# Unpacking packed edge counts on other engines, and routing one-hots built by broadcast operations

**Trace summary.** The page is one execution under the profiler, slowest core; times in us unless marked ns, Lnnn a source line. Parts: engine busy times, 40 slices in busy tenths (PEclk is TensorE's granted clock), DMA queues, the critical chain, the costliest instruction groups (busy, mean ns, idle before and its releaser), DMA issues.

```text
span 702.6 us, 10909 instructions
## 1 busy us (share of the span) xinstructions
PE 610.7 (87%) x3673; PEld 514.3 (73%) x3673; DVE 399.8 (57%) x997; ACT 254.1 (36%) x452; POOL 137.7 (20%) x210
## 2 busy tenths in 40 slices
PE   3979747799979997999897999990998888999996
PEld 3938736469966996699656999990466666799995
DVE  5968697874447444766564221217448249557763
ACT  0031100576637663666211233220101600365572
POOL 2040361130000000011103555531101003112100
PEclk9989967999999998999996999996899999799999
DMA  7400000112000600010611999936000001012201
GB/s 204 150 15 0 0 1 0 45 48 73 1 1 5 189 0 0 1 61 1 223 39 46 280 355 360 339 120 178 1 0 1 0 1 45 1 48 88 90 0 36
DMA packets 42055, 53.52 MB, mean 76 GB/s; under 512 B 6693, under 2 KB 32754, under 8 KB 41897
## 3 DMA queue, kind: packets, MB, share of 16 engines
q1 hardware_dynamic: 39362, 46.45, 20.9%
q0 software_dynamic: 2400, 6.56, 2.9%
q10 hardware_dynamic: 260, 0.09, 0.1%
HBM read 48.53 MB, written 4.56 MB: 76 GB/s over the span
## 4 chain that ended last, share of the span: by engine, by line
PE 56%; issue 19%; DVE 16%; ACT 4%; DMA 2%; POOL 2%; POOLq 0%; DVEq 0%; SPq 0%; ACTq 0%
PE ps L1723 8%; PE ps L1327 7%; PE ps L1580 7%; PE ps L1589 6%; PE ps L1736 4%; PE ps L1320 4%; PE ps L1631 3%; PE ps L1471 3%; PE ps L1313 2%; PE ps L1516 2%; PE ps L1460 2%; POOL gneg L447 1%; DVE oh_src L757 1%; PE ps L1431 1%; PE ps L1302 1%
## 5 line engine op out<-in xcount | busy, mean ns | idle before, releaser
L1327 PE MATMUL ps<-oh_src,oh_dst 125*125 125x314 bf16 x425 | 64.8, 317 | 25.5 <-DVE oh_dst L759 25.5
L1327 PEld LDWEIGHTS ps<-oh_src,oh_dst 125*125 125x125 bf16 x425 | 60.8, 147 | 29.4 <-DVE oh_dst L759 14.7
L926 DVE CUSTOM_DVE_ANT_0 big<-ps,logc 125x628 f32<-125x628 f32 x60 | 48.7, 811 | 54.1 <-PE ps L1450 51.7
L1471 PE MATMUL ps<-vs,big 125*125 125x64 f32 x600 | 72.1, 267 | 0.0
L1471 PEld LDWEIGHTS ps<-vs,big 125*125 125x125 f32 x600 | 71.9, 188 | 0.0
L584 ACT ACTIVATE big<-big,gneg 125x628 f32<-125x628 f32 x60 | 49.2, 820 | 53.2 <-POOL gneg L447 53.2
L622 ACT ACTIVATE big<-ps,b_moe 128x128 f32<-128x128 f32 x100 | 28.6, 369 | 76.2 <-PE ps L1580 76.2
L1091 DVE COPY big<-ps 128x256 f32<-128x256 f32 x25 | 10.6, 424 | 71.6 <-PE ps L1589 44.1
L1460 PE MATMUL ps<-ident,big 125*125 125x125 f32 x300 | 45.8, 283 | 4.8 <-ACT big L591 4.5
L1516 PE MATMUL ps<-w_g,ident 128*128 128x512 f32 x50 | 30.9, 757 | 19.6 <-DVE ve_lny L708 15.9
L447 POOL TENSOR_TENSOR gneg<-gmax,minus_one 125x1 f32<-125x1 f32 x60 | 13.7, 229 | 154.7 <-DVE gmax L926 154.7
(11 more groups left out here) (351 smaller groups left out, 1217.2 us busy)
## 6 DMA issues: line engine op xcount, KB each, us to landing
ring<-in_moe_w SPq DMA_DIRECT2D x18, 512.0 KB, 5.6
spare<-in_moe_w SPq DMA_DIRECT2D x16, 512.0 KB, 6.1
ring<-in_ffn_w SPq DMA_DIRECT2D x24, 256.0 KB, 3.2
gw<-in_moe_w SPq DMA_DIRECT2D x8, 512.0 KB, 5.5
gw<-in_gw SPq DMA_DIRECT2D x3, 1024.0 KB
rows<-in_rows SPq DMA_DIRECT2D x1, 2375.0 KB
logc<-in_moe_w SPq DMA_DIRECT2D x4, 512.0 KB, 5.7
big<-in_moe_w SPq DMA_DIRECT2D x4, 512.0 KB, 6.1
```

Source lines behind the costliest of these rows:

```text
L926: dve.tensor_tensor_reduce(out=halves(probs[n % 3]), in0=pair(2 * (n % 2), TP), in1=halves(logc[:, n % NT, :]), scale=0.125, scalar=-3.0e3 ...
L1327: ins = mm(ps[0:TP, t, 0:HALF], oh_dst[:, u, t * TP:(t + 1) * TP], oh_src[:, u, 0:HALF], start=first, stop=last, skip_group_check=not (fir ...
L1471: last = mm(ps[0:TP, 6 + h % 2, t * 64:(t + 1) * 64], probs_T[n % 2][:, s, :], vs[:, s, h * 64:(h + 1) * 64], start=(s == 0), stop=(s == N ...
```

**Timings so far.**

| what | value |
|---|---|
| times of three runs | 700.1, 703.49, 704.62 us (median 703.49) |
| profiled execution | 704.49 us, its span 702.6 us |
| busy share of the span | TensorE 87%, VectorE 57%, ScalarE 36%, GpSimd 20% |
| chain that ended last | TensorE 56%, issue 19%, VectorE 16%, ScalarE 4% |

**Computes.**

```python
score = jnp.einsum('ehd,ehd->eh', q[dst], k[src]) / np.sqrt(Dh)
m = jax.ops.segment_max(score, dst, num_segments=N)
ex = jnp.exp(score - m[dst])
denom = jax.ops.segment_sum(ex, dst, num_segments=N)
alpha = ex / denom[dst]
out = jax.ops.segment_sum(alpha[:, :, None] * v[src], dst, num_segments=N)
```

```python
topk_vals, topk_idx = jax.lax.top_k(x @ gate_w + gate_b, 2)
topk_w = jax.nn.softmax(topk_vals, axis=-1)
h = jax.nn.relu(jnp.einsum('bsh,ehf->bsef', x, w1) + b1)
expert_out = jnp.einsum('bsef,efh->bseh', h, w2) + b2
moe = jnp.sum(topk_w[..., None] * jnp.take_along_axis(expert_out, topk_idx[:, :, :, None], axis=2), axis=2)
```

**Patch.** ScalarE no longer copies the packed counts out. For each bank it writes the upper count alone, as an integer, and VectorE then forms the lower count of that bank from the upper one and the PSUM bank itself. Each chunk gets buffers of its own, and the chunks are added on VectorE: the first two together after the last one-hot of chunk 2, the third after the unpacking of chunk 2. GpSimd takes no part. ScalarE's unpacking of chunk 0 moves from ahead of the mixer's q exponentials to behind them. The ten pairs of routing one-hots become four operations on broadcast operands.

```diff
-            def split_counts(k, lower, upper):
-                pool.wait_ge(S("counts_out"), k + 1)
-                own.link(pool.tensor_copy(upper, cnt_upper))
-                own.link(pool.tensor_scalar(lower, upper, -float(FIELD), None, ALU.mult))
...
-            split_counts(0, cnt_lo, cnt_hi)
-            pool.tensor_tensor(cnt_lo, cnt_lo, cnt_new, ALU.add).then_inc(S("counts_added"), 1)
-            pool.wait_ge(S("counts_added"), 1)
-            lower, upper = count[:, :, 0:HALF], count[:, :, HALF:NP]
-            split_counts(1, lower, upper)
             rstd("ln1")
-            own.link(pool.tensor_tensor(lower, lower, cnt_new, ALU.add))
-            own.step(pool.tensor_tensor(cnt_lo, cnt_lo, lower, ALU.add))
-            pool.tensor_tensor(cnt_hi, cnt_hi, upper, ALU.add).then_inc(S("counts_added"), 1)
...
-            def counts(k):
+            def upper_counts(k):
                 act.wait_ge(S("onehot_used"), CHUNKS[k][1])
-                if k:
-                    act.wait_ge(S("counts_added"), k)
-                act.activation(cnt_new, ps[0:TP, 0:NT, 0:HALF], ACT.Copy)
-                act.activation(cnt_upper, ps[0:TP, 0:NT, 0:HALF], ACT.Identity, scale=1.0 / FIELD, bias=to_floor[:])\
-                    .then_inc(S("counts_out"), 1)
+                for t in range(NT):
+                    act.activation(uppers[k][:, t], ps[0:TP, t, 0:HALF], ACT.Identity, scale=1.0 / FIELD, bias=to_floor[:])\
+                        .then_inc(S("upper_counts"), 1)
...
-            counts(0)
             for j in range(4):
...
                 act.activation(eq[:, j % 2, :], ps[:, 5 + j % 3, 0:HALF], ACT.Exp).then_inc(S("mq_exp"), 1)
+            upper_counts(0)
...
+            def lower_counts(k):
+                for t in range(NT):
+                    dve.wait_ge(S("upper_counts"), k * NT + t + 1)
+                    stt(out=lows[k][:, t], in0=uppers[k][:, t], scalar=-float(FIELD), in1=ps[0:TP, t, 0:HALF],
+                        op0=ALU.mult, op1=ALU.add).then_inc(S("counts_out"), 1)
+
+            def add_first_counts():
+                dve.wait_ge(S("counts_out"), 2 * NT)
+                own.step(tt(lows[0], lows[0], lows[1], ALU.add))
+                own.step(tt(uppers[0].bitcast(F32), uppers[0], uppers[1], ALU.add))
+
             def add_last_counts():
-                dve.wait_ge(S("counts_added"), 2)
-                dve.wait_ge(S("counts_out"), 3)
-                own.link(stt(out=cnt_new, in0=cnt_upper, scalar=-float(FIELD), in1=cnt_new, op0=ALU.mult, op1=ALU.add))
-                own.step(tt(count[:, :, 0:HALF], cnt_lo, cnt_new, ALU.add))
-                own.link(tt(count[:, :, HALF:NP], cnt_hi, cnt_upper, ALU.add))
+                lower_counts(2)
+                own.settle()
+                dve.wait_ge(S("counts_out"), 3 * NT)
+                own.step(tt(count_hi, uppers[0].bitcast(F32), uppers[2], ALU.add))
+                own.link(tt(count_lo, lows[0], lows[2], ALU.add))
...
             for t in range(NT):
+                if t == 1:
+                    lower_counts(0)
                 dve.wait_ge(S("mkv_exp"), t + 1)
...
             edges(1, 1)
+            lower_counts(1)
...
             edges(2, 2)
+            add_first_counts()
             evac_T("m1", a_T, 7)
...
-            for k in range(2 * NT):
-                tsc(tile_hot[:, k, :], tile_ids[:], slot[:, 1, k:k + 1], choice_ids[:, k:k + 1], ALU.is_equal, ALU.mult)
-                tsc(row_hot[:, k, :], row_ids[:], slot[:, 2, k:k + 1], None, ALU.is_equal).then_inc(S("hot_ready"), 1)
-            dve.wait_ge(S("hot_ready"), 2 * NT)
+            own.link(tt(tile_hot, tile_ids[:].unsqueeze(1).broadcast_to([TP, 2 * NT, MT]),
+                        slot[:, 1, :].unsqueeze(2).broadcast_to([TP, 2 * NT, MT]), ALU.is_equal))
+            tt(tile_hot, tile_hot, choice_ids[:].unsqueeze(2).broadcast_to([TP, 2 * NT, MT]), ALU.mult)\
+                .then_inc(S("tile_hot_ready"), 1)
+            for k in range(2):
+                z = slice(k * NT, (k + 1) * NT)
+                tt(row_hot[:, z, :], row_ids[:].unsqueeze(1).broadcast_to([TP, NT, SLOT]),
+                   slot[:, 2, z].unsqueeze(2).broadcast_to([TP, NT, SLOT]), ALU.is_equal).then_inc(S("hot_ready"), 1)
+            dve.wait_ge(S("hot_ready"), 2)
```

More of the change, by code:

```diff
@@ L188, in program @@
                  for k in NORMS}
[L190 to L193, removed]
+        count_lo, count_hi = count[:, :, 0:HALF], count[:, :, HALF:NP]
+        lows = [b[0:TP, 0:NT * HALF].rearrange("p (t n) -> p t n", t=NT) for b in (big1, big2)] + [count_lo]
+        uppers = [b[0:TP, NT * HALF:2 * NT * HALF].bitcast(I32).rearrange("p (t n) -> p t n", t=NT)
+                  for b in (big1, big2)] + [count_hi.bitcast(I32)]
         probs = [big1[0:TP, k * NP:(k + 1) * NP] for k in range(2, 5)]
@@ L407, in _ @@
                                pattern=[[32, 4]], channel_multiplier=-1).then_inc(S("constants_ready"), 1)
-            split_counts(0, cnt_lo, cnt_hi)
-            pool.tensor_tensor(cnt_lo, cnt_lo, cnt_new, ALU.add).then_inc(S("counts_added"), 1)
-            pool.wait_ge(S("counts_added"), 1)
-            lower, upper = count[:, :, 0:HALF], count[:, :, HALF:NP]
-            split_counts(1, lower, upper)
             rstd("ln1")
-            own.link(pool.tensor_tensor(lower, lower, cnt_new, ALU.add))
-            own.step(pool.tensor_tensor(cnt_lo, cnt_lo, lower, ALU.add))
-            pool.tensor_tensor(cnt_hi, cnt_hi, upper, ALU.add).then_inc(S("counts_added"), 1)
-            pool.wait_ge(S("counts_added"), 2)
             for ids, pattern, base, down in ((expert_ids, [[1, 16]], 0, 0), (row_ids, [[1, SLOT]], 0, 0),
@@ L430, in _ @@
             pool.memset(ones[:], 1.0).then_inc(S("constants_ready"), 1)
-            pool.wait_ge(S("counts_out"), 3)
+            pool.wait_ge(S("onehot_used"), ET)
             pool.memset(at_sb[:], 0.0).then_inc(S("constants_ready"), 1)
@@ L551, in _ @@
                     .then_inc(S("mkv_exp"), 1)
-            counts(1)
+            upper_counts(1)
             evac_T("m1", a_T, 5)
-            counts(2)
+            upper_counts(2)
             act.wait_ge(S("cols_loaded"), 16)
@@ L1334, in edges @@
                 if k:
-                    pe.wait_ge(S("counts_out"), k)
+                    pe.wait_ge(S("counts_out"), k * NT)
                 for u in range(4):
@@ L1401, in _ @@
                     .then_inc(S("my_done"), 1)
-            pe.wait_ge(S("counts_out"), 3)
+            pe.wait_ge(S("counts_out"), 3 * NT)
             def project(i, first):
@@ L1558, in _ @@
                 pe.transpose(quads(2, 16)[:, t, :], gate[:, t, :], ident[0:TP, 0:TP]).then_inc(S("gate_turned"), 1)
+            pe.wait_ge(S("tile_hot_ready"), 1)
             for k in range(2 * NT):
-                pe.wait_ge(S("hot_ready"), k + 1)
+                if k % NT == 0:
+                    pe.wait_ge(S("hot_ready"), k // NT + 1)
                 last = mm(ps[:, 7, 0:MT], row_hot[:, k, :], tile_hot[:, k, :], start=(k == 0), stop=(k == 2 * NT - 1))
```

**Effect.** The kernel now needs 2.5% less time.

| | kernel before | changed kernel |
|---|---|---|
| median, us | 704.06 (700.1 to 705.54) | 686.04 (685.5 to 687.4) |
| profiled execution, its span, us | 704.49, 702.6 | 687.40, 685.6 |
| busy: TensorE, VectorE, ScalarE, GpSimd, us | 610.7, 399.8, 254.1, 137.7 | 608.5, 389.7, 251.4, 115.6 |

The ratio is 0.9746, with a 95% interval of 0.9704 to 0.9788. VectorE took over the work of GpSimd and yet shows 10.1 us less busy time.

What follows compares the result with a forecast made beforehand. Up to 141 us the kernel was taken as one chain through VectorE, ScalarE and TensorE, with VectorE losing much beside GpSimd. The terms, from the mixer's q to the routing, summed to -14.8 us, giving 689 us, range 683 to 697.

Steps and rivals of the forecast that it cites:

- this mechanism: Up to 141 us: VectorE loses much beside GpSimd; with no counts on GpSimd these stalls go.
- The rival in the prediction: VectorE's slow operations held by something that stays; added work on top, about 712 us; slower by over 1% had 0.03.
- q, k and v: Mixer: minima 7.8 to 1.0 us, k and v start 3.8 us earlier, clock counted 1.2 us; together -5.0.
- The layer norm: Three one-hot operations from 9.8 to 1.1 us, -8.7; GpSimd's small constant operations among one-hots, +1.5.
- The masking after chunk 1: VectorE's five bank operations stand ahead of the masking of kv: +0.7 us.
- The 13 tiles and the end of chunk 2: Tiles at 0.85 of the clock lose less, -1.0; VectorE's changed operations after chunk 2, -0.7 us.
- the forecast of 1.0: The 13 tiles behind the layer norm, at 0.85 of the clock, should lose less: -1.0 us.
- The forecast of -0.7: After chunk 2: two additions and five bank operations for three of 1.8 us, one evacuation delayed half a microsecond.
- The routing: Twenty operations of 4.1 us become four of about 2.2, with five more matmuls behind the last: -1.6 us.

**Why the prediction was right, and where its terms were off.**

**The main cause.** The change is faster because GpSimd no longer holds VectorE. Eight wide GpSimd operations on the counts ran beside VectorE operations that sit on the chain to the end, and those waited: a minimum took 3.87 us where it takes 0.33 without the load, three one-hots took 9.8 us where they need 1.1. The second and the third of them, and the GpSimd additions beside them, in the kernel before:

```profile
98.17 3.35 POOL L415 TENSOR_TENSOR big<-big,count 125x1570 f32<-125x1570 f32 x1
98.41 3.21 DVE L757 TENSOR_SCALAR oh_src<-node_ids,idf 125x314 bf16<-125x314 int16 x1
...
101.48 3.17 POOL L416 TENSOR_TENSOR big<-big,count 125x1570 f32<-125x1570 f32 x1
101.54 3.29 DVE L759 TENSOR_SCALAR oh_dst<-node_ids,idf 125x625 bf16<-125x625 int16 x1
```

Two opposite runs show it. The kernel before with those operations narrowed to 5 columns, and the order and the waits of its unpacking kept (it leaves the first two chunks out of the counts), took 689.10 us beside 704.62: 15.5 us, of the 18.0 that the change gained. The changed kernel with the wide operations put back on a scratch tile that nothing needed took 701.69: 15.7 us above its 686.04 (14.7 by the two ratios to the kernel before, 0.9955 and 0.9746). Clearing the scratch is in that figure, with 0.9 us in the trace; with the load beside q alone, 2.9 us lay between clearing it late and at the start (693.78 and 690.90), most of it in the clock. The prediction said this mechanism, and its direction and range (683 to 697) held.

**The rival in the prediction fell.** It said that if something else held VectorE, its added work would come on top and give about 712 us. The work is there (2.04 to 2.13 us in each chunk for five operations, one for each PSUM bank), but it lies partly beside TensorE's products, and the waits are gone.

**What is held, and what isn't.** In the run with the load put back, beside the same GpSimd multiplication of 4.21 us, the minimum from SBUF to SBUF took 3.86 us (it ended at 45.22, GpSimd's operation at 45.05) and the operation that reads PSUM and one SBUF tensor took its usual 0.48. In the same run five operations with two SBUF inputs at the layer norm took 4.63 us beside GpSimd's additions, where the changed kernel needs 2.06. The Trainium skill, in "SBUF — State Buffer", section "Who interferes with whom", says that the two engines share a pair of ports, taken for a whole instruction, and that a VectorE instruction with two SBUF inputs contends with a GpSimd instruction that reads SBUF; the five operations agree with that, by 4.63 against 2.06 us. The minimum and the one-hots have one SBUF input and fall under another sentence of that section of the Trainium skill, by which an operation of their kind, `tensor_scalar`, contends with GpSimd when it runs in a mode that uses both of VectorE's ports; the trace shows the wait (3.86 against 0.33 us), but not the mode.

**q, k and v: -5.0 forecast, -7.3 measured.** The start of k and v was right (4.2 us earlier, forecast 3.8). Too small was the clock's share. The products of k and v in the kernel before:

```profile
45.51 11.88 PE L1320 MATMUL ps<-w_m,n_T 128*125 128x512 f32 x20 [2.98 <-DVE q_T L797]
```

Behind this gap of 3.0 us in TensorE, they ran at a mean of 0.74 of the clock (0.50, the lower of the two levels, 1.2 GHz, up to 51.6 us, then the upper, 2.4 GHz) and took 11.88 us; without the gap they ran at 1.00 and took 8.75. I had allowed 1.2 us for it after VectorE's bank operations, which in the end delayed nothing here. Putting the load back beside q alone opened the gap again, and k and v took 10.54 us at 0.84. How long the lower level lasts differs from execution to execution: the kernel before with only its routing changed, which has the same instructions up to here and the same gap, took 10.30 us. So 1.6 to 3.1 us of the 7.3 are the clock's.

**The layer norm: -7.2 forecast, -9.2 measured.** The 8.7 us of held one-hots came back as forecast, and half a microsecond more, from a one-hot of 0.89 us beside the end of another GpSimd multiplication. The 1.5 us that I charged for GpSimd's small constant operations among the one-hots was wrong: no one-hot took over 0.39 us, and it was GpSimd that waited, with a cast of 1.92 us that had taken 0.52. It ended at 90.75 us, just behind the five VectorE operations with two SBUF inputs beside it (88.54 to 90.60).

**The masking after chunk 1: +0.7 forecast, +0.3 measured.**

**The 13 tiles and the end of chunk 2: -1.7 forecast, -3.0 measured.** In the trace the tiles ran at full clock (8.90 us for 10.37), 1.5 us, and the unpacking of the last chunk gained 1.5 us and not 0.7. The first of the two is luck of the profiled execution: with the unpacking alone changed, a kernel with the same instructions up to here, the same 65 products took 10.57 us at a clock of 0.84, and the forecast of 1.0 is not borne out. Their rows, in the changed kernel and with the unpacking alone:

```profile
93.81 8.90 PE L1329 MATMUL ps<-oh_src,oh_dst 125*125 125x314 bf16 x65 [1.33 <-DVE oh_dst L741]
...
93.89 10.57 PE L1324 MATMUL ps<-oh_src,oh_dst 125*125 125x314 bf16 x65 [3.94 <-DVE oh_dst L741]
```

The second holds: from the mixer's second input to the floor of the counts (VectorE's first operation on the added counts) it takes 7.83 us in both of these kernels, and 9.33 in the kernel before. The forecast of -0.7 did not follow from the operations that it named, which are longer by 0.6 us (two of 1.8 and five of 0.49 for three of 1.8). What went is ScalarE's first copy of the banks, 1.47 us, and VectorE's wait for ScalarE to finish all five.

**The routing: -1.6 forecast, -1.65 measured in its stretch** (2.79 us from the first one-hot to the first read of the inversion, for 4.44).

**What the sum left out.** Up to the first negated maximum on GpSimd, where the first attention layer's exponentials start, the lead is 18.2 us, 5.0 more than forecast; adding the routing would give 19.8, but the span ends 17.0 ahead. The rest went where the change does not act, much of it in TensorE's clock: the stretch between the first two attention layers cost 1.0 us of the lead, and at the end of attention the same 20 products took 2.30 us before, at a clock of 1.00, and 4.01 after, at 0.55, as these timelines show, the kernel before first:

```profile
341.85 2.30 PE L1471 MATMUL ps<-vs,big 125*125 125x64 f32 x20
```

```profile
324.68 4.01 PE L1473 MATMUL ps<-vs,big 125*125 125x64 f32 x20
```

The profiled execution of the changed kernel took 687.40 us, 1.4 above the median, at a mean clock of 0.940, where the others have 0.945 to 0.948. So 689 us was near 686 partly by luck: early terms too small met a later loss that was not foreseen.

**What the redesign of the unpacking is worth by itself.** Nothing in the time of the kernel: the new unpacking without the new routing took 689.21 us, the old one with a narrowed GpSimd load 689.10. The new one does the work that the narrowed one leaves out. In the traces it is 1.3 us ahead at the floor of the counts (113.38 against 114.64 us), and 1.15 of that is lost behind it, where the same 16 products of the first attention layer's projection took 5.62 us and not 4.47.

**What to carry to other kernels.**

Work on an idle engine is not free if it makes a busy engine wait: look in the timeline for operations of VectorE that take several times their usual length, and for the GpSimd operation that ends just before they do. Such waiting counts as VectorE's busy time, so moving the work onto VectorE can lower its busy time, as here. To test it, run the load alone on a scratch tile that nothing reads, or shrink the load in place, which leaves part of the result out: both cost a few lines, and the waits between the engines' real work stay. Look for what the experiment adds by itself, too: here the clearing of the scratch cost time of its own. And before a stretch of one trace is credited to a change, compare it with other runs that have the same instructions there: the count tiles took 8.90 us in one and 10.57 in another.

**What the hardware showed that was not expected.**

- Clearing a scratch tile of 1,570 columns on GpSimd, a pure write of 1.48 us at 14.5 us, held VectorE's layer norm too: five scalings took 2.99 us where they take 1.96, in both runs with the late clearing. The first product of q came 0.9 us later in one of them and 2.7 in the other, where TensorE's granted clock fell to 0.66 between 18 and 22 us as well.
- The waiting goes both ways: a GpSimd cast of 128 columns took 1.92 us in the changed kernel and 2.48 in the run with the load beside q alone, and ended both times as VectorE's five operations with two SBUF inputs ended. In the kernel before it took 0.52 us beside the same five, so being beside them is not enough; what lets the cast through there stays open.

```profile
104.76 2.09 DVE L713 SCALAR_TENSOR_TENSOR h_R<-mix_R,mv_ln,rows 125x256 f32<-125x256 f32 x5
...
105.65 0.52 POOL L423 CAST row_ids<-ids_i 125x128 f32<-125x128 int32 x1
```

- Behind a gap of 3.0 us in TensorE the 20 products of k and v took 1.6 to 3.1 us more, by the clock: 10.30 to 11.88 us in the five traces with the gap, against 8.75 in the three without it.
